# A graph-attention layer in fp32: narrowing with the Gelu strips stationary, and the added rows made on Pool

### Which function is being tuned?

```python
h = jnp.maximum(_layernorm(x, axis=-1), 0.0)             # x is 2048 x 256
...
ctx = jnp.einsum('hts,shd->thd', probs, v).reshape(T, D)
attn = ctx @ Wo + bo
attn = jnp.where(tmask, attn, 0.0)
ht = ht + attn
ht = layer_norm(ht, ln2_scale, ln2_bias)
ht = jnp.where(tmask, ht, 0.0)
ff = jax.nn.gelu(ht @ W1) @ W2                           # W1 256 x 1024, W2 1024 x 256
return ht + ff                                           # the caller adds x
```

### What does the change do?

`narrow` now keeps a 128-row strip of the Gelu output stationary (`g_hi` or `g_lo`, 128 x 128) and moves 256 columns of `W2`, so `acc` receives 128 rows x 256 features directly; there are 96 matmuls of 256 columns per chunk where there were 48 of 512. `join`, `turn_out`, `narrow_last` and `finish_last` are gone. Pool makes for each chunk the rows to be added, `(htn * gamma2 + beta2) * nodes + x`, in place in `htn` with four operations over 128x1024 (`make_rows`), and `finish` reads `acc` and these rows; it stands after the fifth strip of the next widening. In the last chunk the strips close one after the other, the output goes out in four stores of 128 rows, and the small transpose and reduction for the flag stand ahead of narrowing. The diff without its declarations of semaphores:

```diff
@@ -130,7 +130,8 @@
             g_hi = sb("g_hi", [P, FC, CHUNK], F32R, late)
             g_lo = sb("g_lo", [P, FC, CHUNK], F32R, late)
             xr = sb("xr", [P, TILES, D], F32, late)
-            out_T = sb("out_T", [P, DC, CHUNK], F32, late)
+            gamma2_row = sb("gamma2_row", [P, D], F32, late)
+            beta2_row = sb("beta2_row", [P, D], F32, late)
             g_full = sb("g_full", [P, 2, CHUNK], F32, late)
             result = sb("result", [P, TILES, D], F32, late)
         k_hi = sb("k_hi", [P, GROUPS, S], F32R, att)
@@ -345,6 +346,12 @@
 
 
         ATTENDED = {0: (1, slot4[1]), 2: (2, slot4[0]), 1: (3, acc4), 3: (4, slot4[2])}
+
+        def narrow_place(c, t):
+
+            if c < LAST:
+                return acc4[:, t, :]
+            return (acc if t < 2 else slot[2])[:, t % 2, 0:D]
 
 
         SECOND_A = 2 * TILES + 2
@@ -468,25 +475,24 @@
             sp.wait_ge(kept, 16 * 3)
             sp.dma_start(xr[:], x_rows[:, rows_of(0), :]).then_inc(x_again, 16)
             spread_inverse(LAST)
-            def store_last(ts, ds, results):
-                sp.wait_ge(summed, TILES * LAST + results)
-                sp.dma_start(out_rows[:, rows_of(LAST), ds][:, ts, :], result[:, ts, ds]).then_inc(stored, 16)
+            for dst, src in ((gamma2_row[:], ln2_scale), (beta2_row[:], ln2_bias)):
+                sp.dma_start(dst, row_vector(src)).then_inc(rows2_in, 16)
 
             for c in range(LAST):
+                sp.wait_ge(rows_made, 4 * (c + 1))
+                sp.dma_start(xr[:], x_rows[:, rows_of(c + 1), :]).then_inc(x_again, 16)
                 for half in range(2):
                     ts = slice(half * TILES // 2, (half + 1) * TILES // 2)
                     sp.wait_ge(summed, TILES * c + (half + 1) * TILES // 2)
                     sp.dma_start(out_rows[:, rows_of(c), :][:, ts, :], result[:, ts, :]).then_inc(stored, 16)
-                sp.dma_start(xr[:], x_rows[:, rows_of(c + 1), :]).then_inc(x_again, 16)
                 if c == LAST - 1:
                     sp.wait_ge(ht_kept, 16)
                     sp.wait_ge(q_kept, 32 * NCH)
                     general = load_flag(sp, "sp")
-            store_last(slice(0, TILES), slice(0, P), TILES)
-            for half in range(2):
-                store_last(slice(half * TILES // 2, (half + 1) * TILES // 2), slice(P, D),
-                           TILES + (half + 1) * TILES // 2)
-            sp.wait_ge(stored, 32 * LAST + 48)
+            for t in range(TILES):
+                sp.wait_ge(summed, TILES * LAST + t + 1)
+                sp.dma_start(out_rows[:, LAST * TILES + t, :], result[:, t, :]).then_inc(stored, 16)
+            sp.wait_ge(stored, 32 * LAST + 16 * TILES)
             with sp.If(general):
                 for dst, src in ((k_hi, k_hi_saved), (k_lo, k_lo_saved)):
                     sp.dma_start(dst[:].bitcast(F32), src).then_inc(slow_loaded, 16)
@@ -599,6 +605,30 @@
             pool.wait_ge(y_lo_out, DC)
             make_residual(LAST, 0)
             make_residual(LAST, 1)
+
+            def make_rows(c):
+
+                h = htn[:, rows_of(c), :]
+                pool.wait_ge(y_turned, c + 1)
+                if c == 0:
+                    pool.wait_ge(rows2_in, 16 * 2)
+                if c + 2 < NCH:
+
+                    pool.wait_ge(norm_y, LN2 * (c + 3))
+                nc.gpsimd.tensor_tensor(h, h, gamma2_row[:, None, :].to_broadcast(wide), ALU.mult
+                                        ).then_inc(rows_made, 1)
+                pool.wait_ge(rows_made, 4 * c + 1)
+                nc.gpsimd.tensor_tensor(h, h, beta2_row[:, None, :].to_broadcast(wide), ALU.add
+                                        ).then_inc(rows_made, 1)
+                pool.wait_ge(rows_made, 4 * c + 2)
+                nc.gpsimd.tensor_tensor(h, h, nodes[:, rows_of(c)][:, :, None].to_broadcast(wide), ALU.mult
+                                        ).then_inc(rows_made, 1)
+                pool.wait_ge(rows_made, 4 * c + 3)
+                pool.wait_ge(x_again, 16 * (c + 1))
+                nc.gpsimd.tensor_tensor(h, h, xr[:], ALU.add).then_inc(rows_made, 1)
+
+            for c in range(NCH):
+                make_rows(c)
 
             general = load_flag(pool, "pool")
             with pool.If(general):
@@ -805,7 +835,7 @@
                     act.wait_ge(w1_lo_made, 1)
                     act.wait_ge(kept, 16 * 3)
                 if c >= 2:
-                    act.wait_ge(joined, DC * (c - 1))
+                    act.wait_ge(y_lo_out, DC * (c - 1))
                 for d in range(DC):
                     for dst in (yT_hi, yT[c % 2]):
                         nc.scalar.activation(dst[:, d, :], slot[2][:, d, :], ACT.Identity, bias=beta2_col[:, d:d + 1],
@@ -813,7 +843,7 @@
 
             def gelu(c):
                 if c:
-                    act.wait_ge(narrowed, DC * c)
+                    act.wait_ge(narrowed, TILES * c)
                 for f in range(FC):
                     n = c * FC + f
                     act.wait_ge(widened, n + 1)
@@ -1101,50 +1131,15 @@
                 nc.vector.tensor_tensor(g_lo[:, f, :], g_full[:, f % 2, :], g_hi[:, f, :].bitcast(F32),
                                         ALU.subtract).then_inc(gelu_lo, 1)
 
-            def join(c):
-                if c:
-                    dve.wait_ge(out_turned, 2 * c)
-                for d in range(DC):
-                    dve.wait_ge(narrowed, DC * c + d + 1)
-                    nc.vector.tensor_tensor(out_T[:, d, :], acc[:, d, :], yT[c % 2][:, d, :], ALU.add
-                                            ).then_inc(joined, 1)
-
             def finish(c):
-                dve.wait_ge(x_again, 16 * (c + 1))
+                dve.wait_ge(rows_made, 4 * (c + 1))
                 if c:
                     dve.wait_ge(stored, 32 * c)
                 for t in range(TILES):
                     n = c * TILES + t
-                    dve.wait_ge(out_turned, 2 * c + t // 2 + 1)
-                    nc.vector.scalar_tensor_tensor(out=result[:, t, :], in0=acc4[:, t, :], scalar=nodes[:, n:n + 1],
-                                                   in1=xr[:, t, :], op0=ALU.mult, op1=ALU.add).then_inc(summed, 1)
-
-            def finish_last():
-                def join_part(d, at, width):
-                    ts = slice(at, at + width)
-                    nc.vector.tensor_tensor(out_T[:, d, ts], acc[:, d, ts], yT[LAST % 2][:, d, ts], ALU.add
-                                            ).then_inc(joined, 1)
-
-                def result_part(t, d):
-                    n, ds = LAST * TILES + t, slice(d * P, (d + 1) * P)
-                    nc.vector.scalar_tensor_tensor(out=result[:, t, ds], in0=slot4[0][:, t, ds], scalar=nodes[:, n:n + 1],
-                                                   in1=xr[:, t, ds], op0=ALU.mult, op1=ALU.add).then_inc(summed, 1)
-
-                dve.wait_ge(out_turned, 2 * LAST)
-                dve.wait_ge(narrowed, DC * LAST + 1)
-                join_part(0, 0, CHUNK)
-                dve.wait_ge(x_again, 16 * NCH)
-                dve.wait_ge(stored, 32 * LAST)
-                dve.wait_ge(out_turned, 2 * LAST + 1)
-                for t in range(TILES):
-                    result_part(t, 0)
-                dve.wait_ge(narrowed, DC * NCH)
-                for half in range(2):
-                    join_part(1, half * CHUNK // 2, CHUNK // 2)
-                for half in range(2):
-                    dve.wait_ge(out_turned, 2 * LAST + 2 + half)
-                    for t in range(half * TILES // 2, (half + 1) * TILES // 2):
-                        result_part(t, 1)
+                    dve.wait_ge(narrowed, n + 1 if c == LAST else n // 2 * 2 + 2)
+                    nc.vector.scalar_tensor_tensor(out=result[:, t, :], in0=narrow_place(c, t), scalar=nodes[:, n:n + 1],
+                                                   in1=htn[:, n, :], op0=ALU.mult, op1=ALU.add).then_inc(summed, 1)
 
             def split_second_weight():
                 dve.wait_ge(w2_hi_made, SPLITS)
@@ -1189,7 +1184,9 @@
                         y_apply(1)
                     elif c == 0 and f == 2:
                         invert(LAST)
-                    elif c and f == 1:
+                    elif c == LAST and f == 1:
+                        make_flag()
+                    elif c and f == 4:
                         finish(c - 1)
                 if c < LAST:
                     turned_y_lo(c + 1)
@@ -1201,13 +1198,9 @@
                     y_apply(c + 2)
                 elif c == 2:
                     find_largest()
-                else:
-                    make_flag()
-                if c < LAST:
-                    join(c)
                 if c == 0:
                     add_residual(LAST)
-            finish_last()
+            finish(LAST)
 
             general = load_flag(dve, "dve")
             with dve.If(general):
@@ -1524,8 +1517,9 @@
                     pe.wait_ge(w1_lo_made, 1)
```

(74 more changed lines are left out.)

### What did one profiled run look like?

The page is one execution under the profiler, slowest core; times in us unless marked ns, Lnnn a source line. Parts: engine busy times, 40 slices in busy tenths (PEclk is TensorE's granted clock), DMA queues, the critical chain, the costliest instruction groups (busy, mean ns, idle before and its releaser), DMA issues.

```text
span 488.1 us, 10628 instructions
## 1 busy us (share of the span) xinstructions
PE 472.1 (97%) x4366; PEld 243.2 (50%) x4366; DVE 418.4 (86%) x631; ACT 376.5 (77%) x462; POOL 305.6 (63%) x152
## 2 busy tenths in 40 slices
PE   3999989999999999999999999999999999999995
PEld 1557533343333333343333333343435888888884
DVE  6889499999999999999999999999997977566243
ACT  4887979998998998998998998999995571727150
POOL 1000019977998999999999998999998300000000
PEclk9999999999999999999999999999999999999999
DMA  8997879925432673232763400500000100202021
GB/s 231 243 217 133 157 216 385 346 47 109 172 69 47 76 173 58 44 52 50 77 177 57 77 2 3 186 35 1 2 2 1 46 33 13 87 1 86 1 87 45
DMA packets 53775, 46.93 MB, mean 96 GB/s; under 512 B 35486, under 2 KB 46652, under 8 KB 53212
## 3 DMA queue, kind: packets, MB, share of 16 engines
q1 hardware_dynamic: 51216, 37.30, 28.7%
q0 software_dynamic: 2480, 8.92, 10.4%
q10 hardware_dynamic: 28, 0.01, 0.0%
HBM read 31.93 MB, written 14.81 MB: 96 GB/s over the span
## 4 chain that ended last, share of the span: by engine, by line
PE 72%; DVE 11%; issue 9%; ACT 4%; POOL 3%; DMA 1%; DVEq 0%; POOLq 0%
PE acc L1434 18%; PE slot L1419 16%; PE acc L1452 8%; DVE probs L1044 8%; PE slot L1536 3%; PE slot L1534 3%; PE slot L1535 3%; PE slot L1322 3%; PE acc L1571 2%; PE acc L1573 2%; PE acc L1572 2%; PE slot L1485 2%; POOL added_up L554 2%; DVE stats L865 1%; PE slot L1342 1%
## 5 line engine op out<-in xcount | busy, mean ns | idle before, releaser
L1044 DVE SCALAR_TENSOR_TENSOR probs<-maskT,slot 128x1024 f32<-128x1024 uint16 x256 | 298.0, 1217 | 6.1 <-PE slot L1419 5.7
L759 ACT ACTIVATE probs<-probs 128x1024 f32<-128x1024 f32 x256 | 266.8, 1057 | 22.3 <-DVE probs L1044 4.8
L554 POOL TENSOR_TENSOR added_up<-added_up,probs 128x1024 f32<-128x1024 f32 x96 | 226.8, 2411 | 0.2
L1434 PE MATMUL acc<-probs,V 128*32 128x512 f32 x1024 | 136.3, 604 | 1.8 <-DVE q_lo_staged L970 1.8
L1452 PE MATMUL acc<-probs,ones 128*32 128x256 f32 x1024 | 77.0, 379 | 0.0
L1452 PEld LDWEIGHTS acc<-probs,ones 128*32 128x32 f32 x1024 | 33.3, 110 | 72.8 <-issue 71.2
L1419 PE MATMUL slot<-q_hi,k_hi 32*128 32x512 f32 x512 | 64.4, 493 | 0.9 <-DVE probs L1044 0.3
L823 ACT ACTIVATE g_full<-slot 128x512 f32<-128x512 f32 x32 | 19.3, 602 | 45.2 <-issue 30.0
L1419 PEld LDWEIGHTS slot<-q_hi,k_hi 32*128 32x128 f32 x512 | 24.5, 181 | 59.1 <-DVE probs L1044 54.4
L551 POOL TENSOR_TENSOR added_up<-probs 128x1024 f32<-128x1024 f32 x16 | 38.1, 2406 | 24.9 <-ACT probs L759 15.0
L1419 PE MATMUL slot<-q_lo,k_hi 32*128 32x512 f32 x512 | 51.8, 391 | 0.0
(11 more groups left out here) (144 smaller groups left out, 496.6 us busy)
## 6 DMA issues: line engine op xcount, KB each, us to landing
adj_raw<-in_adj POOLq DMA_DIRECT2D x16, 512.0 KB, 5.5
htn<-in_L_gnn_h_target SPq DMA_DIRECT2D x4, 512.0 KB, 7.4
ht_saved<-htn SPq DMA_DIRECT2D x1, 2048.0 KB, 8.1
k_hi_saved<-k_hi SPq DMA_DIRECT2D x1, 2048.0 KB, 10.2
k_lo_saved<-k_lo SPq DMA_DIRECT2D x1, 2048.0 KB, 14.5
v_saved<-V SPq DMA_DIRECT2D x1, 2048.0 KB, 8.9
inverse<-inverse_saved SPq DMA_DIRECT2D x8, 256.0 KB
maskT<-in_L_gnn_W SPq DMA_DIRECT2D x2, 1024.0 KB, 6.4
```

The source lines that it names most:

```text
L554: nc.gpsimd.tensor_tensor(added_up[:, pair], added_up[:, pair], at(i), ALU.add).then_inc(added, 1)
L759: nc.scalar.activation(p, p, ACT.Exp).then_inc(exped, 1)
L1044: nc.vector.scalar_tensor_tensor(out=probs[:, u % RING], in0=m, scalar=-HALF_EDGE, in1=slot[u % SLOTS][:], op0=ALU.add, op1=ALU.min).then_ ...
L1434: mm = pe.matmul(acc[HD * j:HD * j + HD, 0, :], V[:, i, h * HD:(h + 1) * HD], probs[:, (PAIRS * k + j // 2) % RING, j % 2, :], start=(i == 0),
```

### How long did it take before?

| what | value |
| --- | --- |
| time, median of 3 runs | 491.09 us (490.02 to 492.01) |
| profiled execution: its time, its span | 489.83 us, 488.1 us |
| busy over the span: PE, PEld, DVE, ACT, POOL | 97%, 50%, 86%, 77%, 63% |
| mean granted TensorE clock | 0.998 of full speed |
| PE busy from 424 to 436 us; DVE, ACT, POOL there | 12.00 of 12.00 us; 8.41, 3.38, 0.00 us |
| Pool, one 128x1024 f32 product of `htn` and a row (L570), mean | 2395 ns |
| VectorE, one 128x256 result (L1119), mean | 476 ns |
| VectorE, last normalisation of chunk 3 (L1090, 432.26, 1.38 us) ends | 433.64 us |
| VectorE, fifth `g_lo` of chunk 2 (L1101) | starts 444.20 us, 0.69 us |

### What did the forecast say?

TensorE was taken as the limit from 385 us on, the narrowing matmuls' price deciding. Narrowing +2.1, turnings -3.0 and the end -1.4 summed to -2.3 us: 488.8 us, range 485.5 to 494.0.

### Faster or slower?

The edit cost 1.4% of the run time.

| | before | changed |
| --- | --- | --- |
| time, median of 6 runs | 490.64 us (490.02 to 492.01) | 498.69 us (496.50 to 535.43) |
| ratio to before | 1 | 1.0143 (95%: 1.0124 to 1.0163) |
| span of the profiled execution | 488.1 us | 494.5 us |

The kernel became 1.4% slower (8.1 us by the medians), where 0.5% faster (2.3 us) was forecast; 498.69 us lies above the range of 485.5 to 494.0. One of the six runs of the changed kernel took 535.43 us at a granted clock of 0.849, where the others took 496.50 to 499.51 us at 0.988 to 0.993; it is in the median (498.55 us without it) and not in the ratio. The ratio is not the quotient of the medians, which is 1.016. The profiled execution of the changed kernel was its fastest, 496.50 us, so the profile shows 6.4 of the 8.1 us.

The account below looks back on a forecast made before the run.

Parts of the forecast that it names:

- just ahead of the fifth strip: Next widening: Pool's operations on a chunk's rows end near 443.4 us, VectorE wants them near 444, margin under 1 us.
- no term for that: Pool's four operations per chunk, 2.4 us each: nothing added to the forecast time for them.
- 119 was taken: Narrowing: 119 ns per new 256-column matmul, an estimate between 113 (no loss) and 121 ns.
- the named way to a slower kernel: Narrowing: continuous 128-column loads don't hide, 140 ns per matmul, +10 us, kernel 497 us; slower in all given 0.20.
- +2.1 was taken: Narrowing on TensorE: 384 matmuls of 256 columns instead of 192 of 512 cost +2.1 us.
- The turnings: TensorE: output turnings removed, three times eight (0.87 us each time) and four in the last chunk (0.44 us): -3.0 us.
- -1.4 was taken: Kernel's end: last matmul's start to last result falls from 2.36 us to about 0.9 us: -1.4 us.

### Why was the prediction wrong: Pool's work was priced by its length, not by whom it blocks?

**Main cause.** The change gives Pool sixteen operations of about 2.4 us that read SBUF, and they run while VectorE must subtract the rounded from the full Gelu value (`g_lo`), strip by strip. That instruction reads two tensors in SBUF and does not run beside such an operation of Pool: five of them took 12.52 us in the widening of chunk 2, where one takes 0.69 us undisturbed. With Pool's operations left out the changed kernel took 487.75 us instead of 498.69. With nothing but those operations added, the kernel before went from 490.28 to 496.74 us. With the full Gelu value read from PSUM instead of SBUF, and Pool's work unchanged, the changed kernel took 489.29 us. (The kernel before took 490.64 us beside the changed kernel and 490.28 us beside the other three.)

That it is a block and not a slowing shows in the ends: each of the eleven `g_lo` that Pool lengthened in the widenings of chunks 1 and 2 ends 0.55 us after the end of a Pool operation.

In the Trainium skill, page "SBUF — State Buffer", section "Who interferes with whom", a VectorE instruction with two SBUF inputs contends with a GpSimd instruction that reads SBUF, and one with at most one SBUF input, outside the two-port modes, does not; the ports that the two engines share are an exclusive lock, and the order of issue decides who is blocked. The traces agree on both halves: 2.5 us per `g_lo` with two SBUF inputs, 0.69 us with one in PSUM.

**The step that failed.** The forecast added nothing for Pool's work. It asked only whether Pool's four operations per chunk end before VectorE wants the rows ("just ahead of the fifth strip", "no term for that"), and that wait did not occur: the rows of chunk 1 were done at 447.21 us and first read at 453.23. It did not ask what VectorE runs meanwhile. The term put at nothing measured 10.9 us, the difference between the changed kernel with and without Pool's operations. The kernel before showed the price in one place, the timelines of DVE and of POOL at 388 us, where one such Pool operation already met a `g_lo`:

```profile
388.80 1.57 DVE L1101 TENSOR_TENSOR g_lo<-g_full,g_hi 128x512 fp32r<-128x512 f32 x1
...
392.66 0.69 DVE L1101 TENSOR_TENSOR g_lo<-g_full,g_hi 128x512 fp32r<-128x512 f32 x1
```

```profile
387.43 2.40 POOL L574 TENSOR_TENSOR htn<-htn,rest_row 128x1024 f32<-128x1024 f32 x1
```

Pool's operation ends at 389.83 and the blocked `g_lo` at 390.37, again about 0.55 us later. The mean of `g_lo` over the whole page, 718 ns, hides this one among 32. The attention stage misleads: there Pool adds and VectorE masks side by side for 300 us, and VectorE's instruction takes 1217 ns beside Pool and 1214 ns without; it has one of its inputs in PSUM.

**How the delay became time.** ScalarE has two buffers for the full Gelu value and waits for `g_lo` to free them; TensorE may be three strips ahead. That slack hides part of it. Against the changed kernel without Pool's operations, the stretch from one narrowing to the next grew by 2.2 us (chunk 0 to 1), 5.2 us (1 to 2) and 2.1 us (2 to 3). The third is TensorE's clock: after an idle stretch of 4.94 us its matmuls came 213 ns apart at a granted clock of 0.50 (1.2 GHz) until 459.8 us, some 23 matmuls at 0.093 us extra, 2.1 us. The first two are waits ahead of narrowing, 1.99 and 4.94 us long, for the results of the chunk before, and these the change had moved behind the fifth `g_lo`. The kernel before has them behind the second strip, and with Pool's operations added to it neither narrowing started later; there most of the loss came from one wait of 3.41 us for `yT_lo`, the same subtraction for the transposed `y`, and the clock after it. So where `finish` stands is likely part of the price; no run moved it alone.

**A second miss.** The forecast counted Pool's work chunk by chunk. Nothing held back the rows of chunks 2 and 3, so after those of chunk 1 Pool ran on without a pause from 437.23 to 468.56 and covered the whole widening of chunk 2 and the `yT_lo` after it. With those two sets held back until the last `yT_lo` and the last `g_lo` were through, the changed kernel took 494.29 us.

**What held.** A 128-column weight load hides behind 256 columns: the new matmuls start 120 ns apart (119 was taken, 140 was the named way to a slower kernel, and it did not occur). That is +2.5 us for narrowing (384 x 0.120 - 192 x 0.227) where +2.1 was taken. The turnings are gone: without Pool's operations each stretch between narrowings is 0.2 to 0.3 us shorter than before (+0.6 us for narrowing, -0.9 us for turning). From the start of the last matmul to the last result the kernel before takes 2.36 us and the changed one 0.80, -1.6 us where -1.4 was taken. The rest of what the end gave, 1.1 us, is nearly all the last store: from its issue to its landing took 3.2 us in the kernel before and without Pool's operations, 2.2 us in the changed kernel. With these sizes the sum without the missing term is -2.1 us (-2.3 in the forecast); with Pool's operations left out -2.5 us was measured by the medians, -1.9 us between the spans of the two profiled executions.

**What stays open.** With `g_lo` read from PSUM the kernel is 1.5 us slower than without Pool's operations. It is not `yT_lo`, which is still blocked there: from each narrowing to the next both kernels take 26.78, 23.31 and 22.61 us, within 0.01. In the profiled executions the first narrowing starts 2.4 us later, 1.3 us of it present before widening begins (that execution had 3.4 us at a granted clock of 0.50 at 72 us, in the attention), the rest in the first widening, where TensorE now waits for `g_lo` before it uses a bank again (0.56 us of idle time). Neither part was isolated by a run.

Of the 8.1 us that the changed kernel lost, the 2.1 us at half clock is worked out from the spacing of matmuls, not isolated by a run. Nor does the profile show the 1.7 us beyond its 6.4. Its execution had a mean granted clock of 0.993, those near the median 0.989; that would be some 4 us more at half clock, each costing 0.093 of 0.213, so about 2 us, an estimate.

### What carries over to other kernels?

Before work is moved to an idle Pool, list what VectorE runs at that time and where its operands lie: here instructions with both inputs in SBUF stopped until the Pool operation was over, those with one input in PSUM did not. If the blocked group feeds TensorE, either put one of its inputs into PSUM (9.4 us back here) or hold Pool back by a semaphore until that group is through (4.4 us back, for two of the four chunks). And look in the trace for the slowest instance of a group, not its mean: one outlier beside the engine in question is the price list.

### What did the runs show of the hardware that was not expected?

- A 128x512 `g_lo` of 0.69 us took up to 2.88 us beside Pool operations of 2.2 to 2.8 us that followed each other without a pause: VectorE got in about one instruction per Pool operation.
- Pool pays as well, some 0.3 to 0.4 us for each `g_lo` that it meets: its addition of `x` (L628) took 2.72 us on average in the changed kernel, and 2.40 us in three of four cases where `g_lo` came from PSUM; its product with the mask (L624) took 2.22 us and 1.90 us.
- ScalarE can write Gelu over its own PSUM input, in 0.59 us where 0.60 us went to SBUF, and VectorE can take it from there: `g_lo` took 0.69 us from PSUM as from SBUF. TensorE must then wait for `g_lo` before it uses the bank again, 0.56 us in all here.
